# RWKV block on 8 cores: 16-row state slots with 257-column rows, rsqrt on ScalarE, and small work moved off VectorE

### Which function is being tuned?

```python
xa = _ln(x, ln1_w, ln1_b)
sx = concatenate([state[:, i0 + 1][:, None], xa[:, :-1]], axis=1) - xa
t = tanh((xa + sx * maa_x) @ maa_w1).reshape(B, L, 5, -1)
mw, mk, mv, mr, mg = einsum('blfd,fdc->blfc', t, maa_w2)      # one for each kind
xk = xa + sx * (maa_k + mk)                                    # the same for w, v, r, g
w = exp(-exp(time_decay + tanh(xw @ decay_w1) @ decay_w2))
r, k, v, g = xr @ Wr.T, xk @ Wk.T, xv @ Wv.T, silu(xg @ Wg.T)
def step(s, (k_l, v_l, w_l, r_l)):                             # over the 512 tokens, 16x16 per head
    a = k_l[..., :, None] * v_l[..., None, :]
    out = einsum('bhs,bhst->bht', r_l, faaaa * a + s)
    return a + w_l[..., None] * s, out
gm, gv = mean and variance of y over each head
y = ((y - gm) * rsqrt(gv + EPS)) * gn_w + gn_b
x = x + y * g @ Wo.T
xc = _ln(x, ln2_w, ln2_b); sxc = shifted(xc) - xc
rr = sigmoid((xc + sxc * fmaa_r) @ fWr.T)
kk = square(relu((xc + sxc * fmaa_k) @ fWk.T))
x = x + rr * (kk @ fWv.T)
```

### What does the change do?

- A state slot is fetched from 16 source rows, each repeated 8 times, where it was 8 rows repeated 16 times. A row holds four columns of 257 elements (a zero, then 256 values), so that the states before and after each token are two views of the same columns. To lay v out like this ScalarE copies each projected v group four times (64 partitions at a time) and not once, and the channels are permuted in the weights on the host.
- The copies that save the last column (`carry`) and write the first one (`first`) go from GpSimd to ScalarE, as stages of their own.
- The power of -0.5 of the head variances on GpSimd is replaced by ScalarE's `Abs_reciprocal_sqrt` and one Newton step (four small operations) on GpSimd.
- `head_sums`: the product with `v_rows` goes from VectorE to a copy on ScalarE and a product on GpSimd, for seven of eight groups. `sum_y`: the sum on VectorE becomes a copy on ScalarE and a second centring matmul on TensorE that adds in PSUM, for all groups. `spread`: the product on VectorE becomes a scaled copy on ScalarE and a product on GpSimd, for seven groups.
- The v mixes of the second half go from VectorE to ScalarE (add) and GpSimd (multiply).
- `rows` is two stages of 16-row transfers, kinds of mixes are paired otherwise, `warm` matmuls are added, and the whole order of stages is new.

```diff
+COPIES = 4
...
-MIX_BY_ACT = ((1, "r"), (1, "g"))
+MIX_BY_ACT = ((1, "v"), (1, "r"), (1, "g"))
 NORM_BY_ACT = {1: (2, 3), 2: (0, 1)}
 SHIFT_BY_POOL = {1: (0, 2, 3), 2: (0, 1)}
 BLEND_BY_ACT = (0, 1)
 LOW_BY_ACT = (1,)
 READ_BY_DVE = ()
+SUM_BY_ACT = range(GROUPS)
+VALUE_BY_POOL = range(GROUPS - 1)
+SPREAD_BY_POOL = range(GROUPS - 1)
 VECS = ("ln1_w", "ln1_b", "ln2_w", "ln2_b", "maa_x", "maa_w", "maa_k", "maa_v", "maa_r", "maa_g",
...
+        ("warm", 2), ("fetch", 0, 0, 0), ("fetch", 0, 0, 1), ("fetch", 0, 0, 2), ("stats", 1, 0), ("warm", 2),
+        ("fetch", 0, 0, 3), ("fetch", 0, 1, 0), ("stats", 1, 1), ("norm", 1, 0), ("norm", 1, 1), ("turn", 1, 0),
+        ("shift", 1, 0), ("turn", 1, 1), ("shift", 1, 1), ("low_rank", 0), ("fetch", 0, 1, 1), ("mix", 0, "wv", 0),
+        ("stats", 1, 2), ("mix", 0, "wv", 1), ("mix", 0, "kr", 0), ("rows", 0, 0), ("project", 0, 0, "v"),
+        ("project", 0, 1, "v"), ("mix", 0, "kr", 1), ("project", 0, 2, "v"), ("project", 0, 3, "v"), ("decay", 0),
+        ("mix", 0, "g", 0), ("project", 0, 0, "k"), ("project", 0, 0, "w"), ("fetch", 0, 1, 2), ("fade", 0, 0),
+        ("stats", 1, 3), ("mix", 0, "g", 1), ("norm", 1, 2), ("first", 0, 0, 0), ("project", 0, 0, "r"),
+        ("kv", 0, 0, 0), ("turn", 1, 2), ("norm", 1, 3), ("slot", 0, 0, 0), ("fetch", 0, 1, 3), ("first", 0, 0, 1),
+        ("kv", 0, 0, 1), ("turn", 1, 3), ("shift_scaled", 1), ("kv", 0, 0, 2), ("first", 0, 0, 2), ("first", 0, 0, 3),
...
-        xxx = sb("xxx", [P, G, N])
+        v_late = sb("v_late", [P, 2, Q, 1 + N])
+        xxx = v_late[:, 0, :, 1:1 + N]
         t_all, tanhs = sb("t_all", [P, N]), sb("tanhs", [DECAY + LORA, N])
         td, tg = slice(0, DECAY), slice(DECAY, DECAY + LORA)
         mixed = {k: sb(f"mixed_{k}", [P, G, N]) for k in KINDS}
         pr, v_rows = (sb(n, [P, 2, N]) for n in ("pr", "v_rows"))
-        v_all = [sb("v_first", [P, Q, N]), xxx]
+        v_all = [sb("v_first", [P, 2, Q, 1 + N]), v_late]
         e_w = sb("e_w", [P, 2, N])
         gate = sb("gate", [P, HALVES, G, N])
 
 
-        state, carried = sb("state", [P, BUFS, 1 + Q * N]), sb("carried", [P, G, SLOTS, Q])
+        state, carried = sb("state", [P, BUFS, Q * (1 + N)]), sb("carried", [P, G, SLOTS, Q])
         diag, fin_y, fin_s = (sb(n, [P, N]) for n in ("diag", "fin_y", "fin_s"))
-        head_var, head_rs = sb("head_var", [P, TILES, HG]), sb("head_rs", [P, TILES, HG])
+        head_var, head_rs, newton = (sb(n, [P, TILES, HG]) for n in ("head_var", "head_rs", "newton"))
...
+        def before(n):
+            return columns(n)[:, :, 0:N]
+
+        def after(n):
+            return columns(n)[:, :, 1:1 + N]
...
-                    sp.wait_ge(v_set, G * (b + 1))
+                    sp.wait_ge(edge_set, b + 1)
+                    sp.wait_ge(v_set, COPIES * G * (b + 1))
                 if n >= BUFS:
                     sp.wait_ge(red_done, n - BUFS + 1)
                     sp.wait_ge(carry_set, min(n - BUFS + 1, G * SLOTS))
-                runs = v_all[b][32 * i + g:32 * i + 32:G, :, :].rearrange("p q t -> p (q t)")
-                repeated = runs.unsqueeze(1).to_broadcast([HG, HEAD, Q * N])
-                sp.dma_start(state[:, n % BUFS, 1:1 + Q * N], repeated).then_inc(v_in[n % BUFS], 16)
-
-            def rows(s):
+                runs = v_all[b][G * (i % 2) + g::HG, i // 2, :, :].rearrange("p q t -> p (q t)")
+                repeated = runs.unsqueeze(1).to_broadcast([HEAD, HG, Q * (1 + N)])
+                sp.dma_start(state[:, n % BUFS, :], repeated).then_inc(v_in[n % BUFS], 16)
+
+            def rows(s, h):
 
                 b, g = divmod(s, G)
-                sp.wait_ge(v_set, G * (b + 1))
+                sp.wait_ge(v_set, COPIES * G * (b + 1))
                 wait(sp, dv_set, s - 1)
                 for q in range(Q):
-                    sp.dma_start(v_rows[32 * q:32 * q + 32, s % 2, :], v_all[b][g::G, q, :]).then_inc(v_rows_in[s % 2], 16)
+                    sp.dma_start(v_rows[32 * q + HEAD * h:32 * q + HEAD * h + HEAD, s % 2, :],
+                                 v_all[b][64 * h + g:64 * h + 64:G, h, q, 1:1 + N]).then_inc(v_rows_in[s % 2], 16)
...
-                                            state[:, n % BUFS, q * N:q * N + N], start=(i == 0), stop=(i == SLOTS - 1))
+                                            before(n)[:, q, :], start=(i == 0), stop=(i == SLOTS - 1))
...
                 pe.wait_ge(y_set, s + 1)
-                nc.tensor.matmul(ps_f[:, 0:N], center, fin_y[:, :], start=True, stop=True)\
-                    .then_inc(cen_full, 1)
+                pe.wait_ge(dv_set, s + 1)
+                last = nc.tensor.matmul(ps_f[:, 0:N], center, fin_y[:, :], start=True, stop=s not in SUM_BY_ACT)
+                if s in SUM_BY_ACT:
+                    last = nc.tensor.matmul(ps_f[:, 0:N], center, diag[:, :], start=False, stop=True)
...
                 if kind == "v":
-                    nc.scalar.activation(v_all[b][:, g, :], src, ACT.Copy).then_inc(v_set, 1)
+                    for half in range(2):
+                        for into in range(2):
+                            nc.scalar.activation(v_all[b][64 * into:64 * into + 64, half, g, 1:1 + N], src[64 * half:64 * half + 64, :],
+                                                 ACT.Copy).then_inc(v_set, 1)
                 elif kind == "r":
...
+            def first(b, g, i):
+                n = SLOTS * (G * b + g) + i
+                if n == 0:
+                    act.wait_ge(small_in["later"], 16)
+                if b:
+                    act.wait_ge(carry_set, SLOTS * g + i + 1)
+                act.wait_ge(v_in[n % BUFS], 16 * (n // BUFS + 1))
+                nc.scalar.activation(columns(n)[:, :, 0], (s0, carried)[b][:, g, i, :], ACT.Copy).then_inc(first_set, 1)
+
+            def carry(g, i):
+                n = SLOTS * g + i
+                act.wait_ge(scan_set, Q * n + Q)
+                nc.scalar.activation(carried[:, g, i, :], columns(n)[:, :, N], ACT.Copy).then_inc(carry_set, 1)
+
+            def head_sums(s):
+                if s not in VALUE_BY_POOL:
+                    return
+                act.wait_ge(diag_full, s + 1)
+                nc.scalar.activation(diag[:, :], ps_f[:, 0:N], ACT.Copy).then_inc(sums_set, 1)
+
+            def sum_y(s):
+                if s not in SUM_BY_ACT:
+                    return
+                act.wait_ge(red_done, SLOTS * (s + 1))
+                wait(act, yg_set, s)
+                nc.scalar.activation(fin_y[:, :], ps_y[:, 0:N], ACT.Copy).then_inc(y_set, 1)
+
             def centre(s):
+                nc.scalar.activation(unread[:, :], eps[:, :], ACT.Abs_reciprocal_sqrt)
                 act.wait_ge(cen_full, s + 1)
                 nc.scalar.activation(fin_y[:, :], ps_f[:, 0:N], ACT.Copy).then_inc(yc_set, 1)
                 wait(act, yn_set, s)
@@ -706,14 +772,23 @@
 
             def variance(s):
                 act.wait_ge(var_full, s + 1)
-                nc.scalar.activation(head_var[:, :, :], ps_f[:, 0:TILES * HG].rearrange("p (t h) -> p t h", t=TILES),
-                                     ACT.Identity, bias=eps[:, :]).then_inc(hvar_set, 1)
+                by_tile = ps_f[:, 0:TILES * HG].rearrange("p (t h) -> p t h", t=TILES)
+                nc.scalar.activation(head_var[:, :, :], by_tile, ACT.Identity, bias=eps[:, :]).then_inc(hvar_set, 1)
+                wait(act, hrs_set, s)
+                nc.scalar.activation(head_rs[:, :, :], by_tile, ACT.Abs_reciprocal_sqrt, bias=eps[:, :]).then_inc(first_rs_set, 1)
 
             def spread(s):
                 act.wait_ge(hrs_set, s + 1)
-                nc.scalar.activation(fin_s[:, :].rearrange("p (t j h) -> p t j h", t=TILES, j=HEAD),
-                                     head_rs[:, :, :].unsqueeze(2).to_broadcast([P, TILES, HEAD, HG]), ACT.Copy)\
-                    .then_inc(rep_set, 1)
+                for t in range(TILES):
+                    nc.scalar.activation(fin_s[:, P * t:P * t + P].rearrange("p (a h e) -> p a h e", a=HG, h=HG),
+                                         head_rs[:, t, :].unsqueeze(1).unsqueeze(3).to_broadcast([P, HG, HG, 2]), ACT.Copy)\
+                        .then_inc(rep_set, 1)
+
+            def scaled(s):
+                if s not in SPREAD_BY_POOL:
+                    return
+                act.wait_ge(rs_full, s + 1)
+                nc.scalar.activation(fin_s[:, :], ps_f[:, 0:N], ACT.Copy, scale=half_gn[:, 0, s % G:s % G + 1]).then_inc(spread_set, 1)
...
-                wait(dve, y_set, s)
+                wait(dve, cen_full, s)
                 nc.vector.scalar_tensor_tensor(diag[:, :], pr[:, s % 2, :], vec("faaaa", s % G), ps_k[s % 2][:, 0:N],
                                                ALU.mult, ALU.mult).then_inc(diag_set, 1)
 
             def head_sums(s):
+                if s in VALUE_BY_POOL:
+                    return
                 dve.wait_ge(diag_full, s + 1)
-                dve.wait_ge(v_rows_in[s % 2], 16 * Q * (s // 2 + 1))
...
```

(100 more changed lines are left out.)

108 lines of the change are left out of this document (51 added, 57 removed).

### What does the profiler show before the change?

How to read it: one execution, slowest core, us unless ns; L and a number is a source line. 1 busy time by engine, 2 the same in 40 slices (tenths; PEclk the granted TensorE clock), 3 DMA queues, 4 the chain that set the end, 5 groups by cost and what they waited for, 6 DMA issues and landing times. The chain is left out here.

```text
span 256.8 us, 3215 instructions; the slowest of 8 cores (249.1 to 256.8 us)
## 1 busy us (share of the span) xinstructions
PE 208.1 (81%) x1080; PEld 133.3 (52%) x1080; DVE 175.0 (68%) x297; ACT 67.7 (26%) x171; POOL 158.4 (62%) x157
## 2 busy tenths in 40 slices
PE   6858999818939989929879859775869959999995
PEld 2435777505627666626536435344544525745944
DVE  3714246498899999398996699793999920249204
ACT  2213123330301322112323103352132316144230
POOL 2306365537779999877987469985889877021000
PEclk9795799986967999788997979999597999999999
DMA  6996015555551598554495522578554010000002
GB/s 158 291 335 230 0 36 125 126 133 128 130 163 52 128 168 228 131 163 147 109 163 158 173 109 66 130 154 142 158 132 101 4 41 0 3 0 33 11 0 82
DMA packets 9185, 29.78 MB, mean 116 GB/s; under 512 B 1136, under 2 KB 2800, under 8 KB 8144
## 3 DMA queue, kind: packets, MB, share of 16 engines
q1 hardware_dynamic: 8304, 25.01, 38.6%
q10 hardware_dynamic: 864, 4.56, 5.5%
HBM read 10.69 MB, written 1.05 MB: 46 GB/s over the span
## 5 line engine op out<-in xcount | busy, mean ns | idle before, releaser
L1026 POOL TENSOR_TENSOR state<-state,pr 128x1024 f32<-128x1024 f32 x32 | 71.8, 2244 | 2.6
L849 DVE TENSOR_TENSOR state<-state,ps_k 128x1024 f32<-128x1024 f32 x32 | 38.6, 1211 | 19.4 <-DMA state<-v_first 13.7
L862 DVE TENSOR_TENSOR_SCAN state<-ps_k,carried,state 128x256 f32<-128x256 f32 x64 | 42.6, 730 | 0.2
L862 DVE TENSOR_TENSOR_SCAN state<-ps_k,c_later,state 128x256 f32<-128x256 f32 x64 | 42.4, 729 | 0.1
L511 PE MATMUL ps_y<-state,c_later 128*32 128x256 f32 x256 | 20.7, 408 | 8.9 <-POOL state L1026 8.6
L1031 POOL TENSOR_TENSOR head_rs<-head_var,minus_half 128x16 f32<-128x16 f32 x8 | 23.3, 2913 | 1.8 <-ACT head_var L709 1.8
L400 PE MATMUL ps_a<-mixed_r,W_Wr 128*128 128x256 f32 x64 | 20.2, 475 | 0.0
L463 PE MATMUL ps_d<-t_all,c_lora 32*128 32x256 f32 x64 | 16.8, 444 | 4.2 <-DVE mixed_v L830 4.0
L400 PE MATMUL ps_a<-mixed_g,W_Wg 128*128 128x256 f32 x64 | 19.4, 458 | 0.0
L400 PE MATMUL ps_a<-mixed_v,W_Wv 128*128 128x256 f32 x64 | 18.3, 446 | 0.0
L400 PEld LDWEIGHTS ps_a<-mixed_r,W_Wr 128*128 128x128 f32 x64 | 14.9, 241 | 5.4 <-issue 2.7
(11 more groups left out here) (102 smaller groups left out, 312.8 us busy)
## 6 DMA issues: line engine op xcount, KB each, us to landing
state<-v_first SPq DMA_DIRECT2D x16, 512.0 KB
state<-xxx SPq DMA_DIRECT2D x16, 512.0 KB
W_Wv<-in_Wv ACTq DMA_DIRECT2D x1, 1024.0 KB, 10.9
W_Wk<-in_Wk ACTq DMA_DIRECT2D x1, 1024.0 KB, 10.0
W_Wr<-in_Wr ACTq DMA_DIRECT2D x1, 1024.0 KB, 13.4
W_Wg<-in_Wg ACTq DMA_DIRECT2D x1, 1024.0 KB, 15.2
W_Wo<-in_Wo SPq DMA_DIRECT2D x1, 1024.0 KB, 14.3
W_fWr<-in_fWr SPq DMA_DIRECT2D x1, 1024.0 KB, 16.0
```

The lines of the kernel that those rows point to most:

```text
L849: nc.vector.tensor_tensor(four, four, ps_k[par][:, 0:N].unsqueeze(1).to_broadcast([P, Q, N]), ALU.mult)\
L862: nc.vector.tensor_tensor_scan(column, ps_k[par][:, N:2 * N], column, (s0, carried)[b][:, g, i, q:q + 1], ALU.mult, ALU.add)\
L1026: nc.gpsimd.tensor_tensor(before, before, pr[:, s % 2, :].unsqueeze(1).to_broadcast([P, Q, N]), ALU.mult).then_inc(rs_set, 1)
```

### How fast was the old version?

| what | value |
|---|---|
| time, median of 3 runs | 264.13 us (261.1 to 268.46) |
| profiled execution, its own time | 258.56 us |
| its span, slowest core | 256.8 us (cores 249.1 to 256.8) |
| granted clock by core | 0.893 to 0.92 |
| TensorE matmul busy | 208.1 us (81%) |
| VectorE busy | 175.0 us (68%) |
| ScalarE busy | 67.7 us (26%) |
| GpSimd busy | 158.4 us (62%) |
| moved by DMA | 29.78 MB, 9185 packets |

### Did it help?

Run time went down by 11.1%.

The changed kernel takes 234.32 us (median of 4 runs, 231.46 to 235.8) against 263.24 us before (4 runs): ratio 0.889, 95% interval 0.869 to 0.909. It is 29 us faster; 253.6 us was forecast, with 244 as the lower end. Every time here is a median over all executions, ratios leave out those in which the cores of one die ran at a lower clock and took longer, and a difference given as a range has it both ways.

The account below looks back on a forecast made before the run. The prediction took VectorE to bound the middle and TensorE the tail. From 264.1 us it took 11.5 for VectorE's lighter work and 2 for the tail, and added 3 for ScalarE: 253.6 us, range 244 to 264.

Parts of the forecast that it names:

- the other order of partitions in the transfers: State transfers: bytes change by 0.4% with the wider rows; nothing booked for their other order of partitions.
- the middle: First state product near 42 us to last scan near 204 us: bounded by VectorE, busy 27.77 of 30 us in one stage.
- The 11.5 us booked for VectorE's lighter work: Products with v_rows, sums, spread multiplications and v mixes leave VectorE, nearly all in the middle: 11.5 us less.
- ScalarE's price, 3 us taken back: Chain from sum to gate: table loads, up to 20 us, and copies waiting for state transfers hold up others; 3 us added.
- 8 to 12 were estimated: GpSimd loses eight powers and 48 small copies, gets short steps and products: some 8 to 12 us less busy.
- the strongest way to the other side: ScalarE's in-order queue delays decay and projections, VectorE waits about 2.5 us per group: 270 us; chance of slower 0.13.
- The tail: After 205 us, bounded by TensorE: one power less ahead and one receptance product moved before it give some 2 us.

### Why the prediction had the direction right and the size wrong

**The main cause is the shape of the state transfers.** Each of the 32 transfers repeats rows of v into 128 partitions, 512 KB. Before, it took 8 source rows and repeated each 16 times; after, 16 rows, each 8 times. The kernel before with nothing changed but this took 246.7 us in place of 262.95; the changed kernel with the 8 rows put back took 257.3 us in place of 234.3. So 16 to 23 us of the 29 us hang on it. The second pair leaves TensorE's busy time and clock in the stretch from the first state product to the last scan as they were (128.9 us at 0.89, 128.8 us at 0.90), so a faster clock isn't what was gained. While transfers ran back to back, 8 source rows kept the DMA engines busy 0.55 of the time at 126 GB/s, 16 rows 1.02 at 253 GB/s. At 126 GB/s a 512 KB transfer takes 4.2 us, at 253 GB/s 2.1 us. VectorE had 4.4 us of work for each slot (139.5 us for 32), and weights and `v_rows` had to be carried beside the transfers. The Trainium skill has the rule on its page "DMA: Bandwidth & Descriptors", section "Why a DMA increments its semaphore by 16 and not by 1": a transfer is spread over the largest number of engines up to 16 that divides the slowest dimension of both access patterns, which is 8 for the one and 16 for the other. The trace agrees: 0.55 against 1.02 of 16 engines busy, while the packets of that queue took 99 us of all engines' time both before and with 16 rows, so they weren't slower but on fewer engines.

**The step that failed: nothing was booked for the other order of partitions in the transfers.** The prediction counted their bytes, found 0.4% more, and gave the new shape no price. The term was worth 16 to 18 us alone. The profile before had shown two signs of it: VectorE waited 19.4 us for state transfers, and in the slices where it did, the DMA engines stood at a steady half at 125 to 133 GB/s, while 335 GB/s had been reached earlier in the same kernel, when its inputs were loaded. The flat half was a limit and not a lack of work, as the 16 rows then showed.

**The step ahead of it: the middle was called bounded by VectorE.** It was the busiest engine there, 27.8 of 30 us in one stage and 24.5 of 25 us in another, but over the whole stretch from the first state product to the last scan it was idle 22.4 of 161.9 us. After the change it is idle 8.7 of 140.2 us. Most of the missed gain was in that idle time, which a sum of the durations taken off VectorE can't hold.

**The 11.5 us booked for VectorE's lighter work were nearly real as work and didn't come out as time.** Its busy time fell by 10.0 us. Beside the kernel of before with 16 source rows, whose stretch was 141.6 us, the changed kernel's is 140.2 us: VectorE has 7.4 us less to do there (138.9 to 131.5 us) and only 1.5 us are gained. TensorE is now busy 128.8 of the 140.2 us, at a clock of 0.90, where it was busy 119.2 us at 0.95; that this is what ate the rest isn't shown. The rest of the difference between these two, spans of 241.7 and 229.7 us, lies ahead of the stretch (3.0 us) and in the tail (55.4 to 47.9 us). The offloads do matter in this order: the 26 operations put back cost 25 us, more than twice the 9.8 us of work that they are. Products that nothing else waits for, 26.9 us of VectorE time, cost 14 to 16 us; some 10 us of the 26.9 are their own work (an estimate from the shortest, 0.39 us), the rest is time in which they were held beside a product of GpSimd. The one multiplication by the spread put back (2.5 us of work) cost 7.5 us, and VectorE's wait for the spread went from 5.5 to 17.8 us. This speaks for the offload sparing VectorE not only duration but a place in a chain of hand-offs, where everything queued behind the waiting operation waits too. How much of the 25 us is the chain isn't separated.

**ScalarE's price, 3 us taken back, was about right as a wait.** The table loads came as counted: 16 more of 1283 ns, 20.5 us, and ScalarE's busy time rose from 67.7 to 114.5 us. From the first state product to the last scan VectorE waited 0.3 us for ScalarE before and 4.1 us after; what share of that is due to the added work isn't separated. But the loads alone were no loss: with the power back on GpSimd and these switches gone, the time did not fall but rose by about 15 us, to 249.5 us in the fastest of four runs. GpSimd came out 15.0 us less busy (158.4 to 143.4 us), where 8 to 12 were estimated. The danger named as the strongest way to the other side, ScalarE's queue holding up projections and decay, is real in another order: the same operations in the old order took 285.2 us, with ScalarE standing 32.6 us before its copies of the last column.

**The tail gained 4.6 us where 2 were forecast**, 52.5 to 47.9 us; TensorE carries 3.1 us less work there (46.2 to 43.1 us busy, 207 matmuls where it was 230), as stages were moved ahead of it. The old operations in the new order have a short tail too, 50.2 us, and the new operations in the old order a long one, 58.0 us.

**The new order is neither the cause nor free to leave out.** The old operations in the new order took 287.5 us, the new operations in the old order 285.2 us, both over 20 us slower than the kernel before. The latter had the 16 source rows too, so beside the 246.7 us of the kernel before with these rows the other new operations cost about 39 us in an order not made for them. What of the remaining 6 to 13 us is due to which offload isn't settled, since each part was undone in an order made for all of them.

### What carries over to other kernels?

Where an engine waits for transfers, look at the busy share of the DMA engines in those very slices: a flat 0.55 with transfers queued meant here that the transfer reached only half of them, and 16 rows on the outer dimension of the source in place of 8 doubled the rate for the same bytes. Before summing the durations that a change takes off the busiest engine, cut the stretch at two events and write down its idle time and what ends it; that term can be larger than the work. Don't judge new operations in an order made for the old ones, nor the other way round: here each half alone was over 20 us slower than neither.

### What did the runs show of the hardware?

- The same 512 KB from SBUF rows to 128 partitions moved at 124 to 135 GB/s from 8 source rows and at 253 GB/s from 16, in both kernels. In the kernel before, the packets of that queue took 99 us of the 16 engines' time with 8 rows and with 16, so the packets weren't slower but spread over half of the engines.
- GpSimd's power of -0.5 on 128x16 took 2913 ns, its multiplications of the same shape 218 to 221 ns: GpSimd's part of the reciprocal root, a Newton step, is 0.86 us in place of 2.9 us. ScalarE's part comes to it, with two table loads of 1283 ns each time.
- A VectorE product of 256 columns with both inputs in SBUF took 0.39 to 0.41 us while GpSimd was idle, and up to 2.36 us beside a product of GpSimd, ending about 0.3 us after it. The product of that width with `v_rows`, whose other input lies in PSUM, took 408 ns in the mean of eight in the kernel before.
